# Two feed-forward phases: five-body loops with two bodies per iteration in place of eight unrolled bodies, and the next group's layernorm load and statistics moved by one body

## What was changed

In both feed-forward phases the bodies of groups 1 to 4 become a loop of two iterations with two bodies each, on every engine; in it the group number is a register, and so are the values waited for and the offsets. Groups 0 and 5 to 7 stay unrolled. The load of x in body g is now that of g+3 instead of g+4, with its wait moved with it; VectorE's statistics move from the end of body g-1's fourth quarter, before that quarter's product is multiplied into y, to the head of body g, ahead of out_stats and of the input scales. The load and statistics of group 3, which stood ahead of the first body, are now in it.

```diff
--- before.py
+++ after.py
@@ -48,7 +48,11 @@
 
 def group_loop(eng, body):
 
-    for g in range(NG):
+    body(0, 0)
+    with eng.Fori(0, (NG - 4) // 2) as i:
+        body(2 * i + 1, 1)
+        body(2 * i + 2, 0)
+    for g in range(NG - 3, NG):
         body(g, g % 2)
 
 
@@ -166,8 +170,8 @@
 
     def sync(sp):
         def load_x(g, p):
-            if isinstance(g, int) and g in (2, 3):
-                sp.wait_ge(t_full, 4 * g - 4)
+            if isinstance(g, int) and g == 2:
+                sp.wait_ge(t_full, 4)
             sp.dma_start(xin[:, p], srcv[g]).then_inc(x_loaded[p], 16)
 
         def load_tiles():
@@ -205,9 +209,9 @@
                 sp.wait_ge(t_full, 4 * NG)
                 conv.load(sp, 0)
                 conv.load(sp, 1)
-            if exists(g + 4):
-                sp.wait_ge(t_full, 4 * g + 12)
-                load_x(g + 4, p)
+            if exists(g + 3):
+                sp.wait_ge(t_full, 4 * g + 8)
+                load_x(g + 3, 1 - p)
             if exists(g - 1):
                 for t in range(FT):
                     sp.wait_ge(y_done, 4 * g - 2 + 2 * t)
@@ -438,6 +442,8 @@
 
         def body(g, p):
             for q in range(4):
+                if q == 0 and exists(g + 3):
+                    stats(g + 3, 1 - p)
                 if q == 0 and X is not None and exists(g - 1):
                     out_stats(g - 1, 1 - p)
                 if exists(g + 1):
@@ -454,8 +460,6 @@
                     out_normalise(g - 1, 1 - p)
                 if q == 3 and exists(g + 1):
                     low(g + 1, 1 - p, KD - 1)
-                if q == 3 and exists(g + 4):
-                    stats(g + 4, p)
                 if q == 2 and X is not None and late(g):
                     dve.wait_ge(scaled, 8 * NG)
                     for i in range(RING):
@@ -709,7 +713,6 @@
                 f.load_w(3)
                 for t in range(FT):
                     f.load_res(0, t)
-                f.load_x(3, 1)
                 group_loop(sp, f.body)
                 f.store(NG - 1, (NG - 1) % 2)
                 f.stored()
@@ -746,7 +749,6 @@
                 f.low(0, 0, KD - 1)
                 f.normalise(2, 0)
                 f.softmax(1)
-                f.stats(3, 1)
                 group_loop(dve, f.body)
                 f.last_stats(1)
                 f.last_normalise(1)
@@ -1453,7 +1455,6 @@
             s2.load_bias()
             for t in range(FT):
                 s2.load_res(0, t)
-            s2.load_x(3, 1)
             for t in range(GT):
                 store_x(AG - 1, t)
             for t in range(GT):
@@ -1716,7 +1717,6 @@
                     s2.normalise(2, 0)
             s2.low(0, 0, KD - 1)
             s2.softmax(1)
-            s2.stats(3, 1)
             group_loop(dve, s2.body)
 
         @block.tensor
```

## The computation

```python
x = x + 0.5 * ffn(layernorm(x)); x = x + attn(layernorm(x)); x = x + 0.5 * ffn(layernorm(x))

def ffn(x):                                   # 8 experts share one weight of signs
    routing = softmax(x @ gate_w.T, axis=1)
    return (x * (routing @ in_channel_scale)) @ sign(weight).T * (routing @ out_channel_scale) + bias
def attn(x):                                  # a 3-tap convolution 1024 -> 768 gives q, k, v
    q, k, v = split(conv(x) + conv_b)         # causal softmax in blocks of 128 tokens, 16 heads of 64
    return (heads(q, k, v) @ wo + bo) @ proj_w + proj_b
```

## Where the time went without the edit

| | |
|---|---|
| median of three runs | 1054.6 us |
| the profiled execution: its own time / span in the trace | 1054.6 us / 1052.5 us |
| busy: PE / DVE / ACT / POOL | 88% / 67% / 43% / 35% of the span |
| a stretch of 25 us in the first phase (125 to 150 us): PE / DVE busy | 22.24 / 18.86 us |
| the same in the second phase (940 to 965 us): PE / DVE busy | 24.68 / 17.05 us |
| PE between 74 and 224 us, waits on f_a_lo of DVE at the in_scale matmul (L603) | 3.8 us, 3 times |

### Its profile

How to read it: one execution, slowest core, us unless ns; L and a number is a source line. 1 busy time by engine, 2 the same in 40 slices (tenths; PEclk the granted TensorE clock), 3 DMA queues, 4 the chain that set the end, 5 groups by cost and what they waited for, 6 DMA issues and landing times.

```text
span 1052.5 us, 15007 instructions
## 1 busy us (share of the span) xinstructions
PE 925.7 (88%) x4960; PEld 701.1 (67%) x4960; DVE 709.7 (67%) x1469; ACT 453.9 (43%) x1127; POOL 369.9 (35%) x307
## 2 busy tenths in 40 slices
PE   3889988887889999897987997999698888999997
PEld 2567766663334787686766886777587666788786
DVE  5777775566998888355487288368729947666552
ACT  3434444441224336234665366345535554334331
POOL 2145555573452120000122143214214442455555
PEclk8799999997999999898997999999999999999999
DMA  9333322312333431854003022211151264333333
GB/s 293 137 121 121 137 85 81 139 60 101 94 117 120 155 136 41 324 176 160 1 2 100 1 81 71 70 40 60 60 131 61 93 259 172 142 137 140 101 128 112
DMA packets 41474, 119.95 MB, mean 114 GB/s; under 512 B 5696, under 2 KB 14912, under 8 KB 40000
## 3 DMA queue, kind: packets, MB, share of 16 engines
q1 hardware_dynamic: 41408, 119.11, 32.6%
HBM read 87.64 MB, written 31.46 MB: 113 GB/s over the span
## 4 chain that ended last, share of the span: by engine, by line
PE 49%; DVE 15%; issue 5%; ACT 5%; DMA 2%; SPq 0%; POOL 0%; POOLq 0%; DVEq 0%; ACTq 0%
PE a_p_g L1762 17%; PE a_p_g L620 11%; PE c_p_m L1217 4%; PE c_p_m L1219 3%; PE c_p_m L1220 3%; PE c_p_m L1221 3%; PE a_p_s L1786 2%; DMA c_raw<-in_conv_w_dram 2%; ACT a_s L1558 2%; DVE a_sums L1662 2%; DVE a_s L1659 2%; PE a_p_o L1810 1%; PE a_p_s L563 1%; DVE c_xs_lo L1624 1%; DVE a_pt L1676 1%
## 5 line engine op out<-in xcount | busy, mean ns | idle before, releaser
L1491 POOL TENSOR_TENSOR a_s<-a_s,a_sums 128x512 f32<-128x512 f32 x64 | 66.7, 1042 | 308.9 <-DVE a_sums L1668 308.9
L272 POOL TENSOR_TENSOR f_y<-f_y,f_res 128x512 f32<-128x512 f32 x64 | 82.9, 1296 | 142.5 <-DVE f_y L474 141.9
L1558 ACT ACTIVATE a_s<-a_s,a_nmx 128x128 f32<-128x128 f32 x256 | 99.3, 390 | 43.0 <-DVE a_nmx L1664 43.0
L1762 PE MATMUL a_p_g<-c_xs_hi,x_room 128*128 128x512 f32 x256 | 97.0, 426 | 18.2 <-DVE c_xs_lo L1624 12.0
L620 PE MATMUL f_p_m<-f_wsign,f_a_hi 128*128 128x512 f32 x256 | 105.0, 410 | 0.0
L620 PE MATMUL a_p_g<-f_wsign,f_a_hi 128*128 128x512 f32 x256 | 102.5, 400 | 0.0
L620 PE MATMUL f_p_m<-f_wsign,f_a_lo 128*128 128x512 f32 x256 | 101.2, 395 | 0.0
L620 PE MATMUL a_p_g<-f_wsign,f_a_lo 128*128 128x512 f32 x256 | 100.4, 392 | 0.0
L1217 PE MATMUL c_p_m<-c_vf,c_ring_f 128*128 128x512 f32 x192 | 86.5, 608 | 10.0 <-DVE c_ring_f L894 6.9
L269 POOL TENSOR_TENSOR f_res<-f_res,f_hbias 128x512 f32<-128x512 f32 x64 | 83.8, 1309 | 9.4 <-DMA f_res<-x_after_attention 6.4
L1219 PE MATMUL c_p_m<-c_vh,c_ring 128*128 128x512 f32 x192 | 77.4, 403 | 8.6 <-DVE c_ring L1100 7.0
(11 more groups left out here) (218 smaller groups left out, 2236.0 us busy)
## 6 DMA issues: line engine op xcount, KB each, us to landing
c_raw<-in_conv_w_dram SPq DMA_DIRECT2D x24, 768.0 KB, 4.3
f_w_raw<-in_w_t_dram SPq DMA_DIRECT2D x8, 1024.0 KB, 10.7
f_res<-in_x_dram SPq DMA_DIRECT2D x16, 512.0 KB, 4.1
x_after_ffn<-f_y SPq DMA_DIRECT2D x8, 1024.0 KB, 6.2
f_xin<-x_after_attention SPq DMA_DIRECT2D x8, 1024.0 KB, 5.0
f_res<-x_after_attention SPq DMA_DIRECT2D x16, 512.0 KB, 4.3
out_dram<-f_y SPq DMA_DIRECT2D x8, 1024.0 KB, 6.4
f_xin<-in_x_dram SPq DMA_DIRECT2D x7, 1024.0 KB, 5.0
```

What stands on the lines that cost most here:

```text
L272: pool.tensor_tensor(y[:, p, t, h], y[:, p, t, h], res[:, t, h], ALU.add).then_inc(y_done, 1)
L1491: pool.tensor_tensor(s[:, r], s[:, r], sums[:, r].unsqueeze(2).broadcast_to([P, 4, P]), ALU.mult).then_inc(probs_ready, 1)
L1558: done = act.activation(s[:, r, h, :], s[:, r, h, :], ACT.Exp, bias=nmx[:, r, h:h + 1], scale=SCALE, accum_out=sums[:, r, h:h + 1])
L1762: mm = pe.matmul(p_g[:, bank, :], a, b, start=n == 0, stop=n == len(pairs) - 1)
```

## Measured

Run time went up by 0.89%.

The changed kernel takes 1063.34 us (median of 6 runs, 1061.84 to 1067.0) against 1055.01 us (median of 6, 1052.64 to 1057.3) for the kernel before: 8.3 us more, ratio 1.0089 with a 95% interval of 1.007 to 1.0106. The profiled execution took 1063.77 us, its span is 1062.0 us (before: 1052.5), and the mean granted TensorE clock is 0.962 against 0.961. The heading at the top of this document speaks of five-body loops; that is a slip, the loop has two bodies in it and runs twice.

A forecast was written before the change was run, and what follows sets the result against it. The prediction took TensorE to set the time of both feed-forward phases, waiting on VectorE in the first. It summed 4.5 (first phase) + 2.7 (late load) + 1.5 (loops) = 8.7 us, so 1063 us, range 1054 to 1074.

The forecast's parts named there:

- The loss in the first phase: First feed-forward phase: moved statistics delay VectorE's scale and low steps, 0.5 to 1.0 us in each of six groups, 4.5 us.
- The plain delay: First phase, VectorE: statistics ahead of out_stats fill its 1.45 us wait for y; about 1.0 us delays later scales and lows.
- the expected rest: First phase: about 1.0 us of the statistics left after VectorE's wait for y and a multiply starting some 0.4 us sooner.
- The step that failed: First phase: the statistics of x, 2.9 us in the fourth quarter, were counted as 2.9 us ahead of out_stats.
- Sooner residual loads help GpSimd, not TensorE: Residual loads no longer stand behind the later x load; this was said to help GpSimd, not TensorE, with no term in the sum.
- The late load at the start of the second phase: Second phase's start: x of group 3 waits behind the attention's last stores, its statistics ending at 897.4; 2.7 us on the path.
- The later bodies of the second phase: Second phase after its start: without out_stats the statistics' 2.9 us fit into the first quarter; no term in the sum.
- 1.5 us for the loops: Looped bodies: jumps cost TensorE little; 1.5 us allowed for register arithmetic ahead of the many waits, without a row of its own.

## Afterwards

### Why the total came out near and none of its three terms did

The main cause of the 8.3 us is where VectorE takes the layernorm statistics in the first phase. Behind the fourth quarter's multiply and ahead of the output's statistics they delay the a_lo that TensorE waits for, and they bring a tiny tensor_scalar under GpSimd's subtractions, which block it. With the loop undone and only this placement changed back, the kernel went from 1065.95 to 1058.42 us, and bodies 2 to 4 of the first phase from 82.93 to 77.12 us.

**The loss in the first phase: direction and path right, size too small.** I expected 0.5 to 1.0 us in each of six groups, 4.5 us, from a delay of about 1.0 us of VectorE. It was 6.2 us in three bodies: 1.5 in body 2, 2.7 in body 3 and 2.0 in body 4. Bodies 5 to 7 have no later group to take statistics of, so six was miscounted from the start, and body 1, which has the statistics too, lost nothing. The plain delay that I worked out was right: in body 4 VectorE starts the output's statistics 3.20 us after TensorE's first input scale (146.47 to 149.67) and 1.11 us before the change (141.04 to 142.15). Of these 2.1 us, 0.9 us are the expected rest and 1.15 us are the stretched tensor_scalar (1.32 for 0.17 us), which I had not foreseen. Leaving out GpSimd's subtractions alone took the stretch away and 2.15 us of the 6.2 with it. The 4.05 us that stay are the plain delay and what the sooner residual loads cost, which was 1.3 us where they alone were changed.

**The step that failed.** I took the statistics' 2.9 us as they stood in the old place. There GpSimd was idle beside the tensor_scalar; in the new place it is at its subtractions. The tensor_scalar, begun at 148.43 us, ended at 149.75 us and the subtractions at 149.73. The four bn_stats instructions that take the output's statistics took 2.46 to 2.47 us with the subtractions beside them (before the change) and without (after it). The Trainium skill, "SBUF — State Buffer", section "Who interferes with whom", states that VectorE in a 2-port mode (which copy, cast and tensor_scalar can enter) and GpSimd contend for a shared port pair, and that the later of the two waits for the whole instruction of the other. The trace agrees: the tensor_scalar took 1.32 us in place of 0.17, about as long as one of the two subtractions, whose pair takes 2.55 us.

**"Sooner residual loads help GpSimd, not TensorE": a cost was put at nothing.** They let GpSimd's addition start ahead of VectorE's normalise, which then took 2.2 us for 1.53. With only SyncE's order changed, bodies 2 and 3 each took 0.63 us more than before.

**The late load at the start of the second phase: right, oversized.** I expected 2.7 us; my own terms, 889.2 plus 5.0 plus 2.9 us, give 897.1, which is 2.3 us behind 894.79. It was 1.7 us, from the issue of the last stores to the first multiply into y, 17.02 us for 15.30, and putting that one load back gave 15.33. The estimate had VectorE's statistics end 14.4 us after that issue; they ended after 13.7: 0.3 us of this is that slip, and 0.4 us is the load's issue, 5.8 us after the stores' issue and not 6.2. The first scale was 1.8 us late by it.

**The later bodies of the second phase: right.** Without the output's statistics and with no subtractions on GpSimd the 2.9 us fit in: 139.42 us from the third multiply to the last, for 139.25.

**1.5 us for the loops: not borne out.** All bodies unrolled again, with the statistics still moved, took 1065.95 us, and its bodies 2 to 4 82.93 us where the looped ones took 82.05. In the second phase the loop shows 0.2 us, 139.42 us for 139.18 unrolled. A one-iteration loop alone, on the kernel before, gave a ratio of 1.0007 (0.9987 to 1.0027), an interval too wide to exclude 1.5 us by itself, and its second looped body took 1.2 us more behind a residual that landed late; why it was late stays open. I had reasoned from 96 matmuls of the attention's loop without a gap, 23.80 us. They all stand at the end of one body, so no jump lies among them; what bears on the jump is that the next body's first products follow them at once (chain that ended last, before):

```profile
666.31 23.80 PE a_p_g L1762 x96
690.11 1.09 PE a_p_s L1786 x16
```

The allowance on top had no row. The Trainium skill, "Runtime: NRT & Kernel Launch", section "Instruction fetch mechanics", warns that a taken branch outside of the prefetched window stalls the engine until its target is fetched. No such stall shows in the first phase: the looped bodies 3 and 4, of which 3 is the one behind the jump back, take 27.73 and 27.70 us and the unrolled ones 27.62 and 27.65.

So the sum of 8.7 us came near to 8.3 by luck: a first-phase term 1.7 us too small stood beside a late load 1.0 us too large and a loop term well over 1 us too large.

### What to carry to other kernels

When an instruction is moved to another place on its engine, ask what runs beside it there, and not only what stands behind it: here a 0.17 us tensor_scalar of VectorE took 1.3 us under a GpSimd instruction. A load that comes in time, or an engine that is freed sooner, can start a neighbour ahead of the critical operation; look for the wait that kept them apart. In a queue that works in order, a load moved by one step may come to stand behind waits of quite another stage.

### What the hardware showed that was not expected

Small operations are hit as hard as large ones: the tensor_scalar of 128x2 took 1.22 and 1.32 us for 0.17, the cast of 128x16 1.22 us for 0.17, and a tensor_tensor of 128x16 with both inputs in SBUF 0.41 us for 0.17, each up to the end of the GpSimd instruction beside it.

TensorE's clock moved some of the profiled executions by 1.5 us, and no tie to the change shows. In body 6 after, one stretch of the windows view (us, then the busy time of PE, PEld, DVE, ACT and POOL, the granted clock, DMA share and GB/s):

```profile
206.00:208.00 2.00, 2.00 (x6) 1.58 (x6) 0.56 (x2) 0.10 (x1) 1.51 (x2) 0.50 1.02 427
```

The granted clock is 0.50, the 1.2 GHz level, and a body's second quarter took 6.00 us (204.00 to 210.00) for 4.48 before. TensorE had been idle for 2.11 us just ahead, but it had been so in the kernel before too, where the clock stayed at 1.00 through this quarter. Of the seven profiles three have this stretch, with 24.74 to 24.76 us for body 6: the changed kernel, the one with all bodies unrolled again, and the kernel before with a loop alone. The other four take 23.17 to 23.20 us there, among them the changed kernel with one load of the second phase put back, whose first phase does the same work. At the end of the first phase, where TensorE has little to do, the granted clock falls to 0.50 in both kernels, from about 236 us before and 246 us after.
